# Moving the splitting of the first two experts' weights between VectorE and GpSimd, and the wait for the routing's constants

### What is the reference?

```python
x = x + _L0_xattn_ref(..., _layernorm(x), ctx_2048)
x = x + _L0_ffn_ref(_layernorm(x), ...)      # attention, then the experts below
x = x + _L1_xattn_ref(_layernorm(x), ctx_2048, ...)
x = x + _L1_ffn_ref(_layernorm(x), ...)

# in _L0_ffn_ref, behind its attention:
residual = x
h = rmsnorm(x, ff_ln_w)
ht = h.reshape(-1, Dx)
logits = ht @ gate_w
top_vals, top_idx = jax.lax.top_k(logits, K)          # K = 2
gates = jax.nn.softmax(top_vals, axis=-1)
out = jnp.zeros_like(ht)
for e in range(E):                                    # E = 8
    we = jnp.sum(gates * (top_idx == e), axis=-1)
    ye = jax.nn.silu(ht @ w1[e]) * (ht @ w3[e]) @ w2[e]
    out = out + we[:, None] * ye
return out.reshape(Bx, Sx, Dx) + residual
```

### What does the change do?

VectorE splits only expert 0: its first four pieces (those of the up projection) after normalising the rows and before it waits for the logits, the other two where both experts were split before. ScalarE rounds the first four pieces ahead of copying the logits. GpSimd, behind its scatters, splits expert 1 and then expert 2. The loading of `ff_w` gets a semaphore of its own, for which alone the normalising waits; VectorE's thresholds, which need the other constants, come after the rows.

```diff
             @block.sync
-                sp.dma_start(ff_w[:, :], io["ff_w"]).then_inc(consts_in, 16)
+                sp.dma_start(ff_w[:, :], io["ff_w"]).then_inc(ff_w_in, 16)
             @block.scalar
+                round_w(0, range(FIRST))        # FIRST = 4
                 act.wait_ge(logits_made, 1)
                 act.activation(logits[:, :, :], cnt_ps[:, 0, :, :], ACT.Copy).then_inc(logits_out, 1)
                 act.wait_ge(gap_done, 1)
                 act.activation(gap_exp[:, :], gap[:, :], ACT.Exp).then_inc(gap_exp_done, 1)
-                round_w(0)
+                round_w(0, range(FIRST, NP))
             @block.tensor
-                pe.wait_ge(consts_in, 96)
+                pe.wait_ge(consts_in, 80)
             @block.gpsimd
-                for i in range(NP):
-                    pool.wait_ge(hi0_done, 2 * NP + i + 1)
-                    if i == NP - 1:
-                        pool.wait_ge(w_ready, 2)
-                    t = rest_piece(pool, 2, i)
-                t.then_inc(w_ready, 1)
+                for e in range(1, HELD):
+                    for i in range(NP):
+                        pool.wait_ge(hi0_done, NP * e + i + 1)
+                        if i == NP - 1:
+                            pool.wait_ge(w_ready, e)
+                        t = rest_piece(pool, e, i)
+                    t.then_inc(w_ready, 1)
             @block.vector
-                dve.wait_ge(consts_in, 96)
-                dve.tensor_scalar(steps_at[:, :], iota_e[:, :], SLOTS + 1.0 / E0, -1.0 / E0, ALU.mult, ALU.add).then_inc(thresholds_set, 1)
+                def split_w0(pieces):
+                    for i in pieces:
+                        dve.wait_ge(hi0_done, i + 1)
+                        rest_piece(dve, 0, i).then_inc(lo0_done, 1)
+
+                dve.wait_ge(ff_w_in, 16)
                 dve.wait_ge(rms_step, 3)
                 for b in range(B):
                     dve.scalar_tensor_tensor(h2[:, b, :], ...).then_inc(h2_done, 1)
+                dve.wait_ge(consts_in, 80)
+                dve.tensor_scalar(steps_at[:, :], iota_e[:, :], SLOTS + 1.0 / E0, -1.0 / E0, ALU.mult, ALU.add).then_inc(thresholds_set, 1)
+                split_w0(range(FIRST))
                 dve.wait_ge(logits_out, 1)
...
-                for e in range(2):
-                    for i in range(NP):
-                        dve.wait_ge(hi0_done, NP * e + i + 1)
-                        t = rest_piece(dve, e, i)
-                    t.then_inc(w_ready, 1)
+                split_w0(range(FIRST, NP - 1))
+                dve.wait_ge(lo0_done, NP - 1)
+                dve.wait_ge(hi0_done, NP)
+                rest_piece(dve, 0, NP - 1).then_inc(w_ready, 1)
```

More of the change, by code:

```diff
@@ L864, in experts0_stage @@
         s = lambda name: m.sem("c_" + name)
-        consts_in, thresholds_set = s("consts_in"), s("thresholds_set")
-        rms_step, h2_done, h2T_made, h2T_out = s("rms"), s("h2"), s("h2T_made"), s("h2T_out")
+        ff_w_in, consts_in, thresholds_set = s("ff_w_in"), s("consts_in"), s("thresholds_set")
+        lo0_done, rms_step, h2_done, h2T_made, h2T_out = s("lo0"), s("rms"), s("h2"), s("h2T_made"), s("h2T_out")
         logits_made, logits_out, top_done, index_done, index_f = s("logits_made"), s("logits_out"), s("top"), s("index"), s("index_f")
@@ L885, in experts0_stage @@
         NP = len(PIECES)
+        FIRST = 4
         def piece(tile, e, i):
@@ L938, in _, with round_w @@
             def _(act):
-                def round_w(e):
-                    for i in range(NP):
+                def round_w(e, pieces=range(NP)):
+                    for i in pieces:
                         act.wait_ge(w_in[e][i], 16)
```

### Where does the old version spend its time?

How to read it: one execution, slowest core, us unless ns; L and a number is a source line. 1 busy time by engine, 2 the same in 40 slices (tenths; PEclk the granted TensorE clock), 3 DMA queues, 4 the chain that set the end, 5 groups by cost and what they waited for, 6 DMA issues and landing times. The chain is left out here.

```text
span 934.1 us, 14206 instructions
## 1 busy us (share of the span) xinstructions
PE 746.4 (80%) x4471; PEld 636.9 (68%) x4471; DVE 542.1 (58%) x1259; ACT 387.4 (41%) x1058; POOL 412.7 (44%) x342
## 2 busy tenths in 40 slices
PE   5316899999996406999999980499939889999996
PEld 4215788888885404888888870367727678988885
DVE  6985786776764652333333335778865757734344
ACT  6813555555553342333333331388826211122210
POOL 0023653443442286258952006645433237754542
PEclk9757999999999557999999995699969999999999
DMA  8032000000000911669871003000002276333411
GB/s 305 12 104 68 1 1 2 1 1 1 1 1 18 381 57 47 221 235 339 277 270 35 24 19 113 12 1 0 1 15 89 68 173 160 95 99 119 111 31 46
DMA packets 38305, 83.00 MB, mean 89 GB/s; under 512 B 6400, under 2 KB 19072, under 8 KB 38176
## 3 DMA queue, kind: packets, MB, share of 16 engines
q1 hardware_dynamic: 25216, 57.76, 19.4%
q0 software_dynamic: 5856, 17.96, 5.6%
q10 hardware_dynamic: 7168, 6.43, 2.2%
HBM read 75.84 MB, written 9.31 MB: 91 GB/s over the span
## 5 line engine op out<-in xcount | busy, mean ns | idle before, releaser
L85 POOL TENSOR_TENSOR e_h_lo<-e_hid,e_h_hi 128x512 fp32r<-128x512 f32 x48 | 67.7, 1410 | 89.2 <-DVE e_h_hi L2019 89.2
L1807 ACT ACTIVATE e_silu<-e_ring 128x512 f32<-128x512 f32 x48 | 28.7, 598 | 139.7 <-PE e_ring L94 139.7
L1947 DVE TENSOR_TENSOR e_gated<-e_ring,e_silu 128x512 f32<-128x512 f32 x48 | 33.2, 691 | 86.0 <-PE e_ring L94 86.0
L680 POOL TENSOR_TENSOR probs_n<-probs,rinv 128x512 f32<-128x512 f32 x32 | 33.3, 1040 | 109.7 <-DVE rinv L752 109.7
L92 PE MATMUL e_ring<-e_yT_hi,e_w_hi 128*128 128x512 f32 x192 | 75.7, 394 | 5.6 <-DVE e_gated L1947 3.4
L898 POOL TENSOR_TENSOR c_w_lo<-c_w_lo,c_w_hi 128x1024 fp32r<-128x1024 f32 (+2 forms) x36 | 74.9, 2113 | 2.4 <-DMA c_w_hi<-in_pack 2.3
L92 PE MATMUL gu_ps<-c_w_hi,xT_hi 128*128 x184 | 73.9, 401 | 2.5 <-POOL c_w_lo L898 1.2
L93 PE MATMUL e_ring<-e_yT_lo,e_w_hi 128*128 128x512 f32 x192 | 75.1, 391 | 0.0
L94 PE MATMUL e_ring<-e_yT_hi,e_w_lo 128*128 128x512 f32 x192 | 74.8, 389 | 0.0
L1241 DVE TENSOR_TENSOR hid<-gu_ps,silu 128x256 f32<-128x256 f32 x92 | 35.8, 389 | 61.3 <-ACT silu L967 61.3
L94 PE MATMUL gu_ps<-c_w_hi,xT_lo 128*128 x184 | 67.9, 369 | 0.0
(11 more groups left out here) (316 smaller groups left out, 2325.8 us busy)
## 6 DMA issues: line engine op xcount, KB each, us to landing
c_w_lo<-in_pack SPq DMA_DIRECT2D x32, 512.0 KB, 6.6
c_w_hi<-in_pack POOLq DMA_DIRECT2D x20, 512.0 KB, 6.8
pack<-in_pack SPq DMA_DIRECT2D x24, 384.0 KB, 3.4
e_share<-c_rows SPq DMA_DIRECT2D x16, 384.0 KB, 5.0
e_share<-c_rows SPq DMA_DIRECT2D x16, 256.0 KB, 5.0
c_w_lo<-in_pack SPq DMA_DIRECT2D x8, 384.0 KB, 9.6
x_slots<-in_zeros SPq DMA_DIRECT2D x1, 2944.0 KB, 11.8
y_slots<-ys ACTq DMA_DIRECT2D x23, 128.0 KB, 2.4
```

The source lines that it names most:

```text
L85: return eng.tensor_tensor(out, x, high.bitcast(fp32), ALU.subtract)
L680: pool.tensor_tensor(pn[g % 2][:, :, :], probs[g % 2][:, :, :], rinv[:, G0 * g:G0 * (g + 1)].unsqueeze(2).to_broadcast([P, G0, P]), ALU.mu ...
L1947: dve.tensor_tensor(gated[n % EARLY_HALVES][:, :], bank(n, 1)[:, :], silu[n % 2][:, :], ALU.mult).then_inc(gated_done, 1)
```

### How long did it take before?

| what | us |
|---|---|
| median of three runs | 932.37 (930.72 to 933.14) |
| profiled execution | 936.19, its span 934.1 |
| PE, DVE, POOL, ACT busy | 746.4, 542.1, 412.7, 387.4 |
| `ff_w` issued, time to landing | 298.61, 2.0 |
| row scale `rrms` ready (POOL L1112, 299.24 + 1.65) | 300.89 |
| logits copied (ACT L948) | 316.29 |
| first scatter issued (POOL L1119) | 322.96 |
| fetch of the first sorted rows (SP L910) | 355.95 |

### Did it help?

New time over old: 0.9936, so faster.

The changed kernel takes 927.00 us (median of 6 runs, 923.05 to 928.22), beside 931.82 us (930.72 to 933.49) for the kernel before: a ratio of 0.9936, 95% interval 0.9916 to 0.9956. It is faster, by 4.8 us where 11.5 were predicted, and outside the predicted range of 917 to 925. The profiled execution took 927.77 us.

A forecast was written before the change was run, and what follows sets the result against it. The prediction took TensorE's wait for the first sorted rows, held up by GpSimd's scatters, as the bound before the TensorE-bound tile loop. Gains of 9.1 us (lock) and 2.4 us (earlier rows) summed to 11.5, giving 921 us, range 917 to 925.

The forecast's parts named there:

- earlier rows: Before the routing: normalising no longer waits for the sixth constant, so rows and routing start about 2.4 us earlier.
- 11.15 us of lock: At GpSimd's scatters: one takes 12.11 us instead of 0.96, locked out while VectorE splits experts 0 and 1.
- 9.1 us: At the scatters: gain claimed from the 11.15 us of lock, with about 2 us remaining for two late pieces.
- its rivals: Strongest: long scatter stays, not VectorE's doing, and ScalarE delays logits some 5 us; about 936 us; chance of slower 0.02.
- The lock left over: Beside the scatters: VectorE still subtracts two of its 12 pieces there, leaving about 2 us of lock.
- The early pieces: Four pieces fit VectorE's 7.79 us wait for the logits, about 1 us each, if the weights land in time.
- Expert 1 on GpSimd: Behind the scatters: 12.33 us per expert, expert 1 ready near 355, expert 2 near 368, early enough for the tile loop.

### Why the direction was right and the size was wrong

**Main cause.** The gain is that VectorE subtracts two pieces instead of twelve beside the scatters: GpSimd's stretch from the first scatter to the fetch of the sorted rows fell from 25.8 us (three traces: 25.79, 25.80, 25.82) to 22.1 us (four traces: 22.12 or 22.13). That is 3.7 us, all on the path, because TensorE waits for those rows. With the new splitting alone the kernel took 927.51 us beside 932.07, 4.6 us less; with the earlier rows alone it took 932.87 beside 930.87 and gained nothing. ScalarE is not the cause: its rounding still runs beside the scatters after the change (10.17 us from 328.69), and they take 0.96 us there.

**The step that failed: 11.15 us of lock.** The prediction read one scatter of 12.11 us beside VectorE's 12.11 us of splitting as the ordinary price. It was that execution's own. (The two are equally long but not the same stretch: the scatter began 0.83 us after the splitting and outlasted it by 0.83.) In the three other traces with the same twelve subtractions behind the routing the scatters pass between them, six of them at 1.22 to 1.97 us instead of 0.96: 3.95 to 3.97 us in all. That subtractions hold up scatters, and where, was right; that GpSimd is ordinarily shut out for the whole of the splitting was wrong. The term was mis-sized by 7.2 us (32.99 against 25.8), and of the 9.1 us that the prediction drew from it 3.7 came. A lock of another length was not among its rivals. The profile had a warning: the profiled execution took 936.19 us, above the three timed runs (930.72 to 933.14), and the prediction took a stall seen only in that execution off the median of 932.37. The warning was smaller than the accident: that execution lay 3.8 us over the median, as its last stage was also 6.5 us shorter than in the second trace. The timed runs are not traced one by one, so how often the whole lock happens stays open; one of four traces had it, and 3 of the 47 later timed runs of the kernel before took 936.19 us or more.

The Trainium skill, "SBUF — State Buffer", section "SBUF: two separate sides", says that the port pair which VectorE and GpSimd share is an exclusive lock held for a whole instruction, and that the other engine blocks fully. The traces agree that there is waiting, but show both forms: a scatter blocked through twelve instructions (12.11 us), and scatters let in between them (1.44 to 1.97 us). The same page, section "Who interferes with whom", says that a VectorE instruction with two SBUF inputs contends with a GpSimd instruction that reads SBUF, but that a `tensor_tensor` did not stall a DMA in its probe. Here subtractions of that kind lengthened an indirect DMA, from 0.96 to as much as 12.11 us, and the measurement decides; which of GpSimd's reads or writes had to wait no run shows.

**The lock left over** after the change was put at about 2 us for the two late pieces. It was 0.26 us (one scatter at 1.22 us).

**The early pieces** went into VectorE's wait for the logits as said: four subtractions in 4.10 us, and 1.21 us of waiting left. The weights landed in time: ScalarE had rounded the four pieces at 311.41 and copied the logits at 314.09, so it did not hold them back.

**The earlier rows, put at 2.4 us, were over-counted.** With its wait for the other constants gone, the normalising started 2.39 us after the stage's first load instead of 4.95, but it now lies wholly beside GpSimd's addition into `x`, and the two slow each other: the normalising took 6.94 us instead of 5.21, the addition 6.79 instead of 6.04. Of the eight instructions of the normalising, those beside the addition followed each other at about 0.87 us and those behind it at 0.40; before, about half lay beside it, after, all eight. With the wait put back and the new splitting kept, the two took 5.21 and 6.04 us again. What reached the first scatter was 0.97 us (24.35 to 23.38 after the first load), between traces in which TensorE's products for the logits took alike, 6.83 or 6.84 us. The prediction had no term for the addition. Whether the whole time gains that much the runs do not settle: the earlier rows alone came out 2.0 us over the kernel before, and their addition to the new splitting 1.8 us under it, both within the spread.

**Expert 1 on GpSimd** was harmless, as said: both experts' splits took 24.79 us and were done at 366.15, where 368 was forecast; expert 0's tiles ended at 370.90, where 372 was forecast. The tile loop moved as a whole.

**Sum.** 3.7 + 0.97 = 4.7 us from the traces, beside 4.8 us between the first medians and 6.4 us in the later runs. That it fits so closely is partly luck, for single executions differ by as much: in the second trace of the kernel before TensorE's clock was up (0.94) at the products for the logits, which then took 3.86 us, and the first scatter came 21.38 us after the first load. From the first load to the fetch the changed kernel is only 1.7 us ahead of that execution (45.52 against 47.20). The seven other traces had the clock at 0.50 there; what raised it in the one is open.

**What looked like a give-back was not one.** Between the first traces 12.0 us of gain at the start of the last stage became 8.2. But the first trace of before was the exception there too: 54.79 us from the last stage's first load to the stored routing table, with TensorE at its upper clock (2.4 GHz) from the first weights on; the seven others took 58.3 to 61.3 us and had part of it at 1.2 GHz, whichever kernel ran. With 100 small products on TensorE ahead of that stage, whose results nobody reads, the stage was nearly alike in both kernels (59.80 and 58.31 us), and they were 4.9 us apart, not the 11 or so of a gain that the clock had hidden.

### What carries over to other kernels?

Before a stall of one execution is put into a sum, compare that execution's time with the timed runs: a row can be an accident worth several microseconds. A second trace of the unchanged kernel shows which rows repeat, and it is needed even where the times agree, because a slow stretch and a quick one can hide each other. VectorE's two-input subtractions cost GpSimd's scatters time when they lie side by side, and lost none themselves here; putting the subtractions into VectorE's waits is worth the sum of the scatters' lengthening, not VectorE's busy time. A start that is moved earlier is worth what its new neighbours leave of it.

### What was not expected of the hardware?

- The same twelve subtractions, begun 0.83 us before the same scatter (328.85 and 329.68 in one trace, 325.75 and 326.58 in the other), locked GpSimd out for all 12.11 us once and let six scatters through in the other trace. What decides it was not found.
- VectorE's 12 subtractions took 12.10 or 12.11 us in both cases: only GpSimd waited. The normalising, with three operands, did lengthen beside GpSimd's addition: 6.94 us for its eight instructions where all lay beside it, 5.21 where about half did.
- In the changed kernel with TensorE kept busy, its clock was up through 9 us of products of 128 and 512 columns and fell behind the gate's 32 products of 32 columns, although TensorE was busy throughout (4.00 of 4.00 us, then a granted clock of 0.66). In the first trace of before it stayed up behind the same products (1.00 from 709 us on).
